# Who copies each group's turned x in the two feed-forward layers: VectorE or ScalarE

## The chip, the cores and the metric

The kernel runs on one core of one Trainium2 chip. The metric is device time in microseconds (us) for one execution. Five instruction streams run side by side on the core and meet only through semaphores: TensorE (PE, with its weight loads PEld), VectorE (DVE), ScalarE (ACT), GpSimd (POOL) and SyncE (SP), which here only issues DMAs.

## The reference, cut to what matters

The block is a macaron: half a feed-forward layer, attention, half a feed-forward layer again. The change touches the feed-forward layers alone.

```python
def _L0_ffn_ref(x, Wr, br, W1, b1, W2, b2):          # x: 16 x 256 x 128, 8 experts, DFF 512
    xt = x.reshape(-1, Hd)
    probs = softmax(xt @ Wr + br);  gate = max(probs);  idx = argmax(probs)
    h1 = maximum(einsum('th,ehf->etf', xt, W1) + b1[:, None, :], 0.0)
    ye = einsum('etf,efh->eth', h1, W2) + b2[:, None, :]
    y = einsum('te,eth->th', one_hot(idx), ye) * gate[:, None]

x = x + 0.5 * _L0_ffn_ref(_layernorm(x), ...)
x = x + _L0_attn_ref(_layernorm(x), ...)              # 16 heads of 64, rotary embedding
x = x + 0.5 * _L0_ffn_ref(_layernorm(x), ...)
```

Only the expert that the router chose for a token counts in the result.

## The kernel before, in words

The 4096 tokens stand as 32 tiles of 128 rows. A feed-forward layer (`n` is 0 for the first, 1 for the second) first sorts the normalised rows by expert: GpSimd scatters them to DRAM (`grouped_x`), so that 48 groups of 128 rows come out, each of one expert. The scatter is in two parts: groups 0 to 23 and 24 to 47 in the first layer, 0 to 31 and 32 to 47 in the second.

Then the groups are multiplied. For group j, with p = j % 2 and r = j % 4:

- SP loads the rows into `XG[r]` (L291).
- TensorE turns them, rows to columns, into PSUM bank 0 or 7 (`turn_x`, L335).
- VectorE copies the turned rows to SBUF, into `XT[p]` (`copy_x`, L797). In the second layer it also writes `token[j]` from the last column of `XG` (L799), and SP may load `XG[r]` anew only after that.
- ScalarE copies the expert's W1 into `W1_tile[p]` (`copy_w1`, L483).
- TensorE multiplies the two into bank 1+p (L358): the "W1 step".
- The bias and ReLU take bank 1+p to `HT`: VectorE does it for even groups (L787), ScalarE for odd ones (L492), four instructions each.
- TensorE multiplies `HT` by W2 (L374): the "W2 step".
- VectorE adds b2 (`add_b2`, L808). SP stores the result, or in the second layer GpSimd scatters it (L899).

All orders are written out by hand. TensorE's slot j is: W1 step of j, turn of j+2, W2 step of j-2. The W1 step of j waits for W1_tile, for `XT` and for the ReLU of j-2, which has to leave the bank. VectorE's tile j is: `copy_x` of j+2, ReLU of j if j is even, a register load of the next group's expert number (L774), `add_b2` of j-2, and then extra work. ScalarE's slot j is: `copy_w1` of j+2, ReLU of j if j is odd, a register load (L472).

The extra work on VectorE differs by stretch. In the first layer, tiles 0 to 31 have none. From tile 32 on, each tile adds one tile of finished results to X (`add_back`, L722) and measures it (`bn_stats`, L844, L854); this starts only when the gathers of GpSimd have landed. Ahead of tile 44 VectorE computes the next layer norm's factors (`norm_stats`, L538 to L547), with a square root on ScalarE between (`act_sqrt`, L440), which stands there behind the ReLU of group 45. In the second layer, tiles 0 to 17 carry the routing of the last eight token tiles (`route_late`), of which tile 12 reads PSUM bank 0 (`route_counts`, L624). TensorE's counts for it come in slot 12, and TensorE waits for that reading before the W1 step of 14. ScalarE has an exponential with a table load between its slots 11 and 12 (L451). GpSimd scatters the last eight token tiles between its scatters of results 18 to 25 (L878). Tiles 42 to 47 each carry four `add_back`.

Of the kernel before, what the change touches and what calls it, by code (L numbers as in the profile page):

```python
# [22 lines left out]
ALU = mybir.AluOpType  # L23
ACT = mybir.ActivationFunctionType
AX = mybir.AxisListType

P = 128
BATCH, SEQ, D = 16, 256, 128
HEADS, HEAD = 16, 64
EXPERTS, DFF = 8, 512  # L30
TILES = BATCH * SEQ // P
# [10 lines left out]
RING = 4  # L42
# [8 lines left out]
C_TOKEN = C_TIX + MAX_GROUPS  # L51
# [35 lines left out]
def macaron_kernel(nc, x, wq, wk, wv, wo, wr, br, w1, b1, w2, b2, consts, out):  # L87
# [11 lines left out]
    with ExitStack() as ctx:  # L99
        def sb(name, shape, dt=F32):  # L100
            return ctx.enter_context(nc.sbuf_tensor(name, shape, dt))
# [4 lines left out]
        bank = [ctx.enter_context(nc.psum_tensor(f"bank{n}", [P, 512], F32)) for n in range(8)]  # L106


        con = sb("con", [P, C_ALL])
# [28 lines left out]
        XG = sb("XG", [P, RING, D + 1])  # L138
        token = sb("token", [P, NG], U32)
        XT = sb("XT", [P, 2, P])  # L140
# [128 lines left out]
        LOGIT_BANK, X_BANK = 6, (0, 7)  # L269
# [3 lines left out]
        def tiles_of(n, part):  # L273
            return range(TOKENS[n][part], TOKENS[n][part + 1])
# [178 lines left out]
        def ffn_scalar(act, s, n):  # L453
            if n == 0:
                act_sqrt(act, of_part(0, 0), s.var_ready, 1, s.sqrt_ready)
                for g in range(TOKENS[0][1] // ROW):
                    turned_out(act, s, g)
                    if g == 1:
                        act.wait_ge(wr_spread, 1)
                        for k in range(2):  # L460
                            act.activation(Wr_all[:, k * 4 * P:(k + 1) * 4 * P], bank[(2, 7)[k]][:, :], ACT.Copy
                                           ).then_inc(wr_all_set, 1)
                act_sqrt(act, of_part(0, 1), s.var_ready, 2, s.sqrt_ready)
                exps(act, s, 0, 0)
                for g in range(TOKENS[0][1] // ROW, TILES // ROW):
                    turned_out(act, s, g)
                exps(act, s, 0, 1)

            experts = [act.alloc_register(f"act_f{n}_expert{r}") for r in range(RING)]

            def load_expert(q, r):
                act.reg_load(experts[r % RING], expert_of[0:1, bass.ds(q * RING + r, 1)])  # L472

            def expert(r):
                return act.snap(experts[r % RING], min_val=0, max_val=EXPERTS - 1)

            def copy_w1(q, r):

                j, p = q * RING + r, r % 2
                e = expert(r)  # L480
                if not (isinstance(j, int) and j < 2):
                    act.wait_ge(s.h_mm, j - 1)
                act.activation(W1_tile[:, p, :], W1[:, bass.ds(e * DFF, DFF)], ACT.Copy).then_inc(s.w1_set, 1)  # L483

            def relu(q, r):
                j, p = q * RING + r, r % 2
                e = expert(r)
                act.wait_ge(s.h_mm, j + 1)
                if not (isinstance(j, int) and j < RING):
                    act.wait_ge(s.y_mm, j - 3)  # L490
                for c in range(FC):
                    ins = act.activation(HT[:, r, c, :], bank[1 + p][:, c * P:(c + 1) * P], ACT.Relu,  # L492
                                         bias=b1_col[:, bass.ds(e * FC + c, 1)])
                ins.then_inc(s.ht_out_act, 1)

            def slot(q, r, w1=True, ahead=True):
                if w1:
                    copy_w1(q + (r + 2) // RING, (r + 2) % RING)
                if r % 2 == 1:
                    relu(q, r)  # L500
                if ahead:
                    load_expert(q + 1, r)

            act.wait_ge(s.routed, PARTS if n == 0 else 1)
            if n == 0:
                act.wait_ge(w1_in, 16)
            for r in range(RING):
                load_expert(0, r)
            copy_w1(0, 0)
            copy_w1(0, 1)  # L510
            for r in range(RING):
                slot(0, r)
                if n == 1 and r == 3:
                    act_sqrt(act, of_part(1, 1), s.var_ready, 2, s.sqrt_ready)
            if n == 0:
                with act.Fori(1, NG // RING - 1) as q:
                    for r in range(RING):
                        slot(q, r)
            else:
                for q in range(1, LAST_EARLY // RING - 1):  # L520
                    for r in range(RING):
                        slot(q, r)
                        if q * RING + r == 11:
                            exps(act, s, 1, 1)
                act.wait_ge(s.routed, PARTS)
                with act.Fori(LAST_EARLY // RING - 1, NG // RING - 1) as q:
                    for r in range(RING):
                        slot(q, r)
            q = NG // RING - 1
            for r in range(RING):  # L530
                if n == 0 and r == 2:
                    act_sqrt(act, slice(0, PT - RING), ln2_var, 1, ln2_sqrt)
                slot(q, r, w1=r < 2, ahead=False)
# [192 lines left out]
        def route_late(dve, s, j):  # L726

            last = range(TILES - QT, TILES)
            if j == 0:
                for t in last:  # L730
                    dve.bn_stats(stats[:, t, :], X[:, t, :]).then_inc(s.measured, 1)
                dve.wait_ge(s.measured, TILES)
                aggregate(dve, tiles_of(1, 1))
                norm_begin(dve, of_part(1, 1), s.var_ready)
            if j == 1:
                dots(dve, slice(TILES - 2, TILES - 1), TILES - 2)
            if j == 2:
                dots_sum(dve, TILES - 2, TILES - 2)
            if j == 3:
                dots(dve, slice(TILES - 1, TILES), TILES - 1)  # L740
            if j == 4:
                dots_sum(dve, TILES - 1, TILES - 1)
            if j == 5:
                norm_end(dve, of_part(1, 1), s.sqrt_ready, 2)
            if j == 6:
                dve.wait_ge(dot_sum, TILES)
                route_dots(dve, 1)
            if j == 7:
                route_best(dve, s, 1, 1)
            if j == 8:  # L750
                route_one_hot(dve, s, 1, 1)
            if j in (9, 10, 11, 15):
                first = TOKENS[1][1] + 2 * (9, 10, 11, 15).index(j)
                normalise(dve, s, range(first, first + 2))
            if j == 12:
                wide = len(tiles_of(1, 1)) * EXPERTS
                left = bank[X_BANK[0]][:, P:P + 2 * wide]
                route_counts(dve, s, 1, 1, left[:, 0:wide], left[:, wide:2 * wide])
            if j == 13:
                route_tiles(dve, s, 1, 1)  # L760
            if j == 14:
                route_places(dve, s, 1, 1)
            if j == 16:
                route_experts(dve, s, 1, 1)
            if j == 17:
                route_gate(dve, s, 1, 1)

        def multiply(dve, s, n):
# [21 lines left out]
                if ahead:  # L790
                    load_expert(q, r + 1)

            def copy_x(j, r):
                dve.wait_ge(s.xt_mm, j + 1)
                if not (isinstance(j, int) and j < 2):
                    dve.wait_ge(s.h_mm, j - 1)
                dve.tensor_copy(XT[:, r % 2, :], bank[X_BANK[r % 2]][:, 0:P]).then_inc(s.xt_out, 1)  # L797
                if n == 1:
                    dve.tensor_tensor(token[:, bass.ds(j, 1)], XG[:, r % RING, D:D + 1],  # L799
                                      con[:, bass.ds(C_TOKEN + TILES + j, 1)], ALU.min).then_inc(s.token_set, 1)  # L800

            def add_b2(j, r, rounds):

# [5 lines left out]
                                  ALU.add).then_inc(s.y_out, 1)  # L809

            load_expert(0, 0)
            for j in range(2):
                copy_x(j, j)
            for j in range(RING):
                copy_x(j + 2, j + 2)
                relu(0, j)
                if j >= 2:
                    add_b2(j - 2, j - 2, None)
                if n == 1:
                    route_late(dve, s, j)  # L820
# [1 line left out]
            last = NG // RING - 1  # L822

            def tile(q, r, ahead=True, more=True):
                if more:
                    copy_x(q * RING + r + 2, r + 2)
                relu(q, r, ahead)
                add_b2(q * RING + r - 2, (r - 2) % RING, None if isinstance(q, int) and q == 1 and r < 2
                       else q if r >= 2 else q - 1)
# [25 lines left out]
            else:  # L855
# [5 lines left out]
                for q in range(LAST_EARLY // RING, last + 1):  # L861
                    for r in range(RING):
                        j = q * RING + r
# [670 lines left out]
```

## Time and profile before

| | us |
|---|---|
| median of 3 runs | 998.89 |
| lowest, highest | 997.22, 1000.02 |
| the profiled execution | 995.51 |
| its span in the trace | 993.7 |
| mean granted TensorE clock | 0.964 of full speed |
| first feed-forward layer, group stage | about 64 to 168 |
| attention | about 169 to 872 |
| second feed-forward layer, group stage | about 872 to 980 |

The time of an execution holds 1.8 us beside the span. In all views a time is from the start of the span. A bracket at the end of a row names how long the engine sat idle before it, and who ended the idle time. Ends of matmuls are modelled, so an instruction that follows a matmul can start a little before the matmul's recorded end.

### The profile page before, as it was taken

The page shows a single profiled execution, that of the slowest core. Times are in us where ns is not written, and L with a number is a line of the kernel's source. Part 1 is how long each engine was busy: PE and PEld are TensorE (multiplying, and loading weights), DVE is VectorE, ACT ScalarE, POOL GpSimd, SP SyncE. Part 2 cuts the span into 40 slices and gives each one's busy share as a digit, 9 for nine tenths or more (in the row PEclk, how much of TensorE's full clock was granted, in tenths as well). Part 3 has the DMA queues.
Part 4 walks back from the last instruction along what each step waited for, and adds up shares of the span by engine and source line. Part 5 has one row for each costly group of instructions (what it writes and reads, how often), then busy time and mean ns, then how long its engine had stood idle before and what let it go on. Part 6 is the DMA issues. An engine that isn't in the chain of part 4 may idle for free.

```text
span 993.7 us, 22974 instructions
## 1 busy us (share of the span) xinstructions
PE 890.2 (90%) x6369; PEld 670.5 (67%) x6370; DVE 692.0 (70%) x1827; ACT 602.2 (61%) x1823; POOL 361.7 (36%) x406
## 2 busy tenths in 40 slices
PE   4549996889999999999999999999999999889793
PEld 3549986656666666666666666666666666579793
DVE  6636665747878678676766767767687898688454
ACT  2125653656666667767676677676677767656351
POOL 0375230662323232332332333232332377425642
PEclk9569998999999999999999999999999999999897
DMA  9962231322121212211212212212211132112235
GB/s 296 303 154 79 83 86 30 92 69 53 44 53 42 53 43 53 53 48 48 51 44 53 53 45 51 50 46 53 53 48 48 44 80 67 48 47 71 70 91 162
DMA packets 79548, 73.44 MB, mean 74 GB/s; under 512 B 13664, under 2 KB 57728, under 8 KB 79488
## 3 DMA queue, kind: packets, MB, share of 16 engines
q1 hardware_dynamic: 74880, 63.30, 24.9%
q0 software_dynamic: 4608, 9.46, 3.2%
q8 instruction: 22, 0.36, 0.2%
q14 instruction: 38, 0.31, 0.1%
HBM read 20.24 MB, written 18.92 MB: 39 GB/s over the span
## 4 chain that ended last, share of the span: by engine, by line
PE 70%; DVE 8%; issue 7%; POOL 5%; ACT 4%; DMA 4%; DVEq 1%; SPq 0%; ACTq 0%; POOLq 0%
PE bank L987 13%; PE bank L978 12%; PE bank L1005 12%; PE bank L961 8%; PE bank L358 6%; PE bank L374 6%; PE bank L1013 4%; PE bank L967 4%; PE bank L995 3%; POOL XN L915 2%; POOL grouped_x L878 2%; ACT E L1123 1%; DVE X L722 1%; POOL qk L1369 1%; ACT w_raw L1116 1%
## 5 line engine op out<-in xcount | busy, mean ns | idle before, releaser
L1369 POOL TENSOR_TENSOR qk<-qk,w_raw 128x512 f32<-128x512 f32 x128 | 163.4, 1277 | 462.0 <-DMA w_raw<-rot_w 461.9
L1123 ACT ACTIVATE E<-bank,negmax 128x256 f32<-128x256 f32 x512 | 238.6, 479 | 11.7 <-DVE negmax L1210 10.6
L1210 DVE TENSOR_REDUCE negmax<-bank 128x2 f32<-128x512 f32 x256 | 164.0, 682 | 64.2 <-PE bank L978 63.5
L987 PE MATMUL bank<-con,E 128*128 128x128 f32 x1024 | 164.4, 283 | 12.9 <-ACT ET L1116 1.6
L987 PEld LDWEIGHTS bank<-con,E 128*128 128x128 f32 x1024 | 107.2, 140 | 92.5 <-issue 92.1
L978 PE MATMUL bank<-qk 64*128 64x256 f32 x1024 | 145.2, 402 | 2.3 <-POOL qk L1369 2.3
L1203 DVE TENSOR_TENSOR qk<-bank,con 128x512 f32<-128x512 f32 x128 | 87.7, 686 | 82.5 <-PE bank L961 81.1
L978 PEld LDWEIGHTS bank<-qk 64*128 64x128 f32 x1024 | 88.1, 186 | 56.6 <-issue 37.1
L1116 ACT ACTIVATE ET<-bank 128x512 f32<-128x512 f32 x128 | 76.7, 599 | 77.6 <-PE bank L987 77.5
L1116 ACT ACTIVATE w_raw<-bank 128x512 f32<-128x512 f32 x128 | 76.8, 600 | 76.8 <-PE bank L987 75.4
L483 ACT ACTIVATE W_tile<-W 128x512 f32 x96 | 60.2, 629 | 103.9 <-PE bank L358 93.6
L358 PE MATMUL bank<-XT,W_tile 128*128 128x128 f32 x768 | 106.3, 283 | 10.4 <-DVE shared L787 9.7
L1123 ACT ACTIVATION_READ_ACCUMULATOR E<-bank,negmax 128x1 f32 x512 | 108.6, 212 | 0.0
L358 PEld LDWEIGHTS bank<-XT,W_tile 128*128 128x128 f32 x768 | 97.0, 198 | 13.2 <-issue 7.1
L374 PE MATMUL bank<-W,shared 128*128 x768 | 103.8, 280 | 0.4 <-DVE Y L808 0.3
L374 PEld LDWEIGHTS bank<-W,shared 128*128 128x128 f32 x768 | 95.4, 196 | 0.9 <-issue 0.8
L1204 DVE TENSOR_TENSOR rot_w<-bank,con 128x512 f32<-128x512 f32 x128 | 87.0, 679 | 0.0
L961 PE MATMUL bank<-xT_hi,w_hi 128*128 128x256 f32 x256 | 84.1, 329 | 1.7 <-DVE xT_lo L1194 0.9
L878 POOL DMA_INDIRECT grouped_x<-XN,place x64 | 65.3, 1021 | 54.8 <-DVE place L658 37.4
L1013 PE MATMUL bank<-shared,Wo 128*128 128x256 f32 x256 | 76.6, 381 | 0.3 <-DVE shared L1221 0.3
L961 PE MATMUL bank<-xT_lo,w_hi 128*128 128x256 f32 x256 | 72.7, 284 | 0.0
L961 PE MATMUL bank<-xT_hi,w_lo 128*128 128x256 f32 x256 | 71.8, 280 | 0.0
(125 smaller groups left out, 1431.5 us busy)
## 6 DMA issues: line engine op xcount, KB each, us to landing
w_raw<-rot_w SPq DMA_DIRECT2D x512, 64.0 KB
XG<-grouped_x SPq DMA_DIRECT2D x48, 64.5 KB
grouped_x<-blank SPq DMA_DIRECT2D x2, 1536.0 KB, 11.1
XG<-grouped_x SPq DMA_DIRECT2D x48, 64.0 KB, 1.9
grouped_y<-Y SPq DMA_DIRECT2D x48, 64.0 KB, 1.5
grouped_x<-blank SPq DMA_DIRECT2D x1, 2064.0 KB, 20.6
X<-in_x SPq DMA_DIRECT2D x4, 512.0 KB, 7.2
W<-in_w SPq DMA_DIRECT2D x1, 2048.0 KB, 13.6
```

The lines of the kernel that those rows point to most:

```text
L358: mm = pe.matmul(bank[1 + p][:, c * P:(c + 1) * P], W1_tile[:, p, c * P:(c + 1) * P], XT[:, p, :], start=True, stop=True)
L374: mm = pe.matmul(bank[5 + p][:, 0:D], HT[:, (r - 2) % RING, c, :], W2[:, bass.ds(e2 * (FC * D) + c * D, D)], start=(c == 0), stop=(c == FC ...
L961: mm = pe.matmul(bank[P_BANK][:, kind * SEQ:(kind + 1) * SEQ], ws[:, 2 * kind + half, cols], xs[:, :], start=(a == 0), stop=(a == 2))
L978: mm = pe.matmul(bank[2 * p + x][:, t * SEQ:(t + 1) * SEQ], qk[rows, j, 0, t * P:(t + 1) * P], qk[rows, j, 1, :], start=True, stop=True)
L987: mm = pe.transpose(bank[T_BANK][:, kt * SEQ + t * P:kt * SEQ + (t + 1) * P], E[:, g % 2, x, t, kt * P:(kt + 1) * P], ident)
L1005: mm = pe.matmul(bank[PV_BANK][HEAD * x:HEAD * x + HEAD, 0:SEQ], V[:, half, kt, i * HEAD:(i + 1) * HEAD], ET[g % 2][:, x, kt * SEQ:(kt + 1 ...
L1013: mm = pe.matmul(bank[WO_BANK][:, 0:SEQ], Wo[:, g, :], OT[:, g, :], start=(g == 0), stop=(g == NP - 1))
L1116: act.activation(ET[g % 2][:, x, :], bank[T_BANK][:, :], ACT.Copy).then_inc(et_set, 1)
L1123: ins = act.activation(E[:, p, x, t, :], bank[2 * p + x][:, t * SEQ:(t + 1) * SEQ], ACT.Exp, bias=negmax[:, p, x, t:t + 1], accum_out=tota ...
L1203: dve.tensor_tensor(qk[:, j, :, :].rearrange("p k s -> p (k s)"), bank[P_BANK][:, :], cos_t, ALU.mult)
L1210: dve.tensor_reduce(negmax[:, p, x, :], bank[2 * p + x][:, :].rearrange("p (t s) -> p t s", t=QT), AX.X, ALU.max, negate=True).then_inc(ma ...
L1369: pool.tensor_tensor(pair, pair, w_raw[:, g % 2, :], ALU.add).then_inc(qk_set, 1)
```

## The change

`copy_x` leaves VectorE and becomes a ScalarE `activation` with the function Copy. In each of ScalarE's slots it stands behind `copy_w1` of the same group and ahead of the ReLU. Its two waits (the turn has been made, the W1 step of two groups before is done) go with it. At the start of a layer the order on ScalarE is now W1 copy 0, x copy 0, W1 copy 1, x copy 1. On VectorE `take_token` remains in the second layer, with the wait for the turn. VectorE gets one new wait: in tile 12 of the second layer it waits for the x copy of group 14 before it reads bank 0, which that copy reads too.

```diff
+            def copy_x(j, p):
+                act.wait_ge(s.xt_mm, j + 1)
+                if not (isinstance(j, int) and j < 2):
+                    act.wait_ge(s.h_mm, j - 1)
+                act.activation(XT[:, p, :], bank[X_BANK[p]][:, 0:P], ACT.Copy).then_inc(s.xt_out, 1)
@@ ffn_scalar
             def slot(q, r, w1=True, ahead=True):
                 if w1:
                     copy_w1(q + (r + 2) // RING, (r + 2) % RING)
+                    copy_x(q * RING + r + 2, r % 2)
                 if r % 2 == 1:
                     relu(q, r)
...
-            copy_w1(0, 0)
-            copy_w1(0, 1)
+            for r in range(2):
+                copy_w1(0, r)
+                copy_x(r, r)
@@ route_late
             if j == 12:
+                dve.wait_ge(s.xt_out, 15)
@@ multiply (VectorE)
-            def copy_x(j, r):
+            def take_token(j, r):
                 dve.wait_ge(s.xt_mm, j + 1)
-                if not (isinstance(j, int) and j < 2):
-                    dve.wait_ge(s.h_mm, j - 1)
-                dve.tensor_copy(XT[:, r % 2, :], bank[X_BANK[r % 2]][:, 0:P]).then_inc(s.xt_out, 1)
-                if n == 1:
-                    dve.tensor_tensor(token[:, bass.ds(j, 1)], ...).then_inc(s.token_set, 1)
+                dve.tensor_tensor(token[:, j:j + 1], ...).then_inc(s.token_set, 1)
...
             def tile(q, r, ahead=True, more=True):
-                if more:
-                    copy_x(q * RING + r + 2, r + 2)
+                if more and n == 1:
+                    take_token(q * RING + r + 2, r + 2)
```

Three places show it in the instruction streams. Names of semaphores: `xt_mm` counts turns, `h_mm` W1 steps, `y_mm` W2 steps, `f0` and `f1` are the layers. "ISA" and REGISTER_ALU rows are register arithmetic of the sequencer.

The first is VectorE in the first layer, in the loop with `add_back`, an odd tile. Before:

```order
L844 BN_STATS stats<-X 128x6
L794 REGISTER_ALU
L796 REGISTER_ALU [waits f0_xt_mm]
L797 COPY XT<-bank 128x128 [waits f0_h_mm]
L774 ISA
L774 TENSOR_LOAD expert_of
L808 ISA [waits f0_y_stored3,f0_y_mm]
```

The same place after:

```order
L852 BN_STATS stats<-X 128x6
L783 ISA
L783 TENSOR_LOAD expert_of
L814 ISA [waits f0_y_stored3,f0_y_mm]
L814 TENSOR_TENSOR Y<-bank,b_all 128x128
```

The copy and two register steps with two waits are gone; the register load of the expert number now follows the measuring at once.

The second is ScalarE in the loop of the first layer, an odd slot. Before:

```order
L483 ISA [waits f0_h_mm]
L483 ACTIVATE W_tile<-W 128x512
L490 REGISTER_ALU [waits f0_h_mm]
L492 ISA [waits f0_y_mm]
L492 ACTIVATE shared<-bank,b_col 128x128
```

The same place after:

```order
L489 ISA [waits f0_h_mm]
L489 ACTIVATE W_tile<-W 128x512
L478 REGISTER_ALU
L481 ACTIVATE XT<-bank 128x128 [waits f0_h_mm,f0_xt_mm]
L496 REGISTER_ALU [waits f0_h_mm]
L498 ISA [waits f0_y_mm]
```

The x copy, with its wait for the turn, now stands between the W1 copy and the odd group's ReLU.

The third is VectorE in tile 12 of the second layer, where it reads the counts from bank 0. Before:

```order
L808 TENSOR_TENSOR Y<-bank,b_all 128x128
L624 COPY R<-bank 128x64 [waits f1_ranked]
L625 COPY R<-bank 128x64 [waits dve_step]
L797 COPY XT<-bank 128x128 [waits f1_h_mm,f1_xt_mm]
L799 TENSOR_TENSOR token<-XG,con 128x1
```

After:

```order
L814 TENSOR_TENSOR Y<-bank,b_all 128x128
L632 COPY R<-bank 128x64 [waits f1_ranked,f1_xt_out]
L633 COPY R<-bank 128x64 [waits dve_step]
L805 TENSOR_TENSOR token<-XG,con 128x1 [waits f1_xt_mm]
L783 TENSOR_LOAD expert_of
```

The reading of bank 0 now also waits for ScalarE's x copy, and the token row has taken over the wait for the turn.

## Rows read from the trace of the kernel before

**Rows 1.** The page, part 1: busy us (share of the span), instructions.
```profile
PE 890.2 (90%) x6369; PEld 670.5 (67%) x6370; DVE 692.0 (70%) x1827; ACT 602.2 (61%) x1823; POOL 361.7 (36%) x406
```

**Rows 2.** What ended TensorE's idle time before the W1 step, L358 (us, times).
```profile
  DVE shared L787: 12.8, 16
  DVE XT L797: 0.4, 1
```

**Rows 3.** The chain that ended last, in order of time: one group where TensorE binds.
```profile
100.29 0.89 PE bank L374 x8
...
101.18 0.89 PE bank L358 x8
102.08 0.11 PE bank L335
```

**Rows 4.** The same chain in tiles 37 and 38: start, length, what.
```profile
140.47 0.06 DVE stats L844
...
140.68 0.06 DVE XT L797
...
140.77 0.31 DVEq L774
...
142.24 0.06 DVE stats L844
...
142.70 0.08 DVE shared L787
```

**Rows 5.** Timeline, TensorE: W1 steps of groups 34 and 42.
```profile
130.67 1.16 PE L358 MATMUL bank<-XT,W_tile 128*128 128x128 f32 x8 [1.05 <-DVE shared L787]
...
148.13 1.16 PE L358 MATMUL bank<-XT,W_tile 128*128 128x128 f32 x8 [0.15 <-DVE shared L787]
```

**Rows 6.** Timeline: from the square root to the W1 step of group 46.
```profile
156.82 1.28 ACT L440 ACT_TABLE_LOAD   x1
...
159.50 0.29 DVE L797 COPY XT<-bank 128x128 f32<-128x128 f32 x1
...
161.45 2.04 PE L358 MATMUL bank<-XT,W_tile 128*128 128x128 f32 x8 [5.44 <-DVE shared L787]
```

**Rows 7.** Groups by form: ScalarE's copies out of PSUM, 512 and 256 wide (busy, mean ns).
```profile
L1116 ACT ACTIVATE ET<-bank 128x512 f32<-128x512 f32 x128 | 76.7, 599 | 77.6 <-PE bank L987 77.5
...
L1111 ACT ACTIVATE shared<-bank 128x256 f32<-128x256 f32 x128 | 49.1, 384 | 32.6 <-PE bank L1005 32.1
```

**Rows 8.** Timeline where TensorE binds: ScalarE's odd slot, TensorE's next odd W1 step.
```profile
102.21 0.63 ACT L483 ACTIVATE W_tile<-W 128x512 f32 x1 [1.27 <-PE bank L358]
...
102.74 1.13 ACT L492 ACTIVATE shared<-bank,b_col 128x128 f32<-128x128 f32 x4
...
104.81 1.06 PE L358 MATMUL bank<-XT,W_tile 128*128 128x128 f32 x8
```

**Rows 9.** Timeline, second layer: W1 steps of groups 2, 10 and 18.
```profile
875.94 1.13 PE L358 MATMUL bank<-XT,W_tile 128*128 128x128 f32 x8 [0.57 <-DVE shared L787]
...
893.24 1.13 PE L358 MATMUL bank<-XT,W_tile 128*128 128x128 f32 x8 [0.26 <-DVE shared L787]
...
909.46 1.13 PE L358 MATMUL bank<-XT,W_tile 128*128 128x128 f32 x8 [0.41 <-DVE shared L787]
```

**Rows 10.** Timeline: ScalarE's table load ahead of slot 12, VectorE reading the counts.
```profile
898.08 1.28 ACT L451 ACT_TABLE_LOAD   x1
...
900.23 0.22 DVE L624 COPY R<-bank 128x64 f32<-128x64 f32 x1
```

**Rows 11.** Timeline: GpSimd's scatter of result 18; TensorE's turn of group 32.
```profile
916.50 0.96 POOL L899 DMA_INDIRECT results<-Y,token  x1 [0.38 <-DVE Y L808]
...
939.86 0.47 PE L335 MATMUL bank<-con,XG 128*128 128x128 f32 x1 [6.52 <-DMA XG<-grouped_x]
```

**Rows 12.** Timeline: VectorE's x copy of group 47; result 44 leaves.
```profile
973.31 0.28 DVE L797 COPY XT<-bank 128x128 f32<-128x128 f32 x1
...
976.41 1.09 POOL L899 DMA_INDIRECT results<-Y,token  x1 [1.19 <-DVE Y L808]
```

More of the change, by code:

```diff
@@ L791, in relu @@
                     load_expert(q, r + 1)
-            def copy_x(j, r):
+            def take_token(j, r):
                 dve.wait_ge(s.xt_mm, j + 1)
-                if not (isinstance(j, int) and j < 2):
-                    dve.wait_ge(s.h_mm, j - 1)
-                dve.tensor_copy(XT[:, r % 2, :], bank[X_BANK[r % 2]][:, 0:P]).then_inc(s.xt_out, 1)
-                if n == 1:
-                    dve.tensor_tensor(token[:, bass.ds(j, 1)], XG[:, r % RING, D:D + 1],
-                                      con[:, bass.ds(C_TOKEN + TILES + j, 1)], ALU.min).then_inc(s.token_set, 1)
+                dve.tensor_tensor(token[:, j:j + 1], XG[:, r % RING, D:D + 1],
+                                  con[:, C_TOKEN + TILES + j:C_TOKEN + TILES + j + 1], ALU.min).then_inc(s.token_set, 1)
             def add_b2(j, r, rounds):
@@ L811, in multiply @@
             load_expert(0, 0)
-            for j in range(2):
-                copy_x(j, j)
+            if n == 1:
+                for j in range(2):
+                    take_token(j, j)
             for j in range(RING):
-                copy_x(j + 2, j + 2)
+                if n == 1:
+                    take_token(j + 2, j + 2)
                 relu(0, j)
```

## The prediction, written before the changed kernel ran

> **What bounds the kernel now.** I read the page's busy shares first, then the idle time ahead of TensorE's W1 step by who ended it, then the chain of waits stretch by stretch. TensorE is busy 90% of the span, VectorE 70% [rows 1]. As an average that says that VectorE does not matter. The waits say where it does: TensorE sat idle 12.8 us ahead of W1 steps until a VectorE ReLU was done, 16 times, but only 0.4 us until an x copy was done [rows 2]. So nobody waits for the copy itself. It counts where it stands ahead of a ReLU on a VectorE that is late.
>
> Where TensorE binds, the chain gives the pace: 0.89 for a W1 step, 0.11 for a turn, 0.89 for a W2 step, so 1.89 us per group, 15.1 per eight [rows 3]. There VectorE waits for TensorE, and a shorter VectorE is worth nothing. Against that pace three stretches are slower.
>
> - First layer, from the W1 step of 34 to that of 42: 148.13 - 130.67 = 17.46 us for eight groups [rows 5]. Excess 2.3.
> - Second layer, from 2 to 10: 893.24 - 875.94 = 17.30 [rows 9]. Excess 2.2.
> - Second layer, from 10 to 18: 909.46 - 893.24 = 16.22 [rows 9]. Excess 1.1. Some 0.4 of it is TensorE's own counting in slot 12, by my estimate from the timeline, so 0.7 can go.
>
> The excess is the most that the change can give in each.
>
> **What a copy costs VectorE.** In the loop of the first layer the odd tile goes from the measuring at 140.47 to the copy at 140.68, and the register load comes at 140.77. The even tile goes from the measuring at 142.24 to the ReLU at 142.70 [rows 4]. Without the copy and its register steps, the load can follow the measuring as it now follows the copy, 0.09 behind it, so an odd tile gives back 0.21. In the even tile half of the 0.46 goes, 0.23 to 0.25. I take 0.45 for a pair of tiles. The low bound is an odd tile that gives nothing, because the 0.31 of the register load is what stands ahead of the b2 add; then a pair gives 0.24. The high bound is the copy's recorded 0.29 each time, 0.58 a pair [rows 6].
>
> **What a copy costs ScalarE.** The trace has no 128-wide copy on ScalarE. The nearest rows are 599 ns for 512 columns and 384 ns for 256 [rows 7]: 0.84 ns a column, which leads to 0.28 us for 128. Its bounds are 0.1 (nearly all overlapped) and 0.38 (no shorter than the 256-wide one). I take 0.28, since the line through two rows of the same operation leads there. Where TensorE binds, an odd slot runs 102.21 to 102.74 for the W1 copy and then 1.13 of ReLU, to 103.87; TensorE's next odd W1 step starts at 104.81 [rows 8]. The cover is 0.94 us, and 0.28 leaves 0.66. The x copy itself would be done at about 103.0 and is wanted at 104.81. Per pair of slots ScalarE has 2 x 0.53 + 1.13 = 2.19 us of work, with two copies 2.75, against TensorE's 3.79. So I cost the copies at nothing where ScalarE has only its normal work.
>
> A rule of the Trainium skill can be weighed here: the page "ScalarE: Activation LUTs", section "What ACT_TABLE_LOAD costs", gives an ACTIVATE without pointer operands 186 ns plus 0.833 ns per column. By it the copy would be an estimated 0.29 us, and the cover 0.65 instead of 0.66.
>
> **First layer.** The stretch begins when gathered rows land; VectorE's tile 32 then starts with a copy and goes on to the ReLU, and that first copy gives 0.30 at once (about the recorded 0.29, [rows 6]). To the ReLU of 40, which the W1 step of 42 waits for, there are four more pairs: 4 x 0.45 = 1.8. Sum 2.1. It stays under the ceiling of 2.3. The gathers hang on result 23, which is made while TensorE binds, so the start does not move. Behind it stands the square root. On ScalarE it is behind the ReLU of 45, which now has the copy of 47 ahead of it: the table load at 156.82 loses 0.28 against its forerunners. On VectorE the copy at 159.50 between the norm and the ReLU of 44 is gone: 0.28 back, and TensorE's W1 step of 46 follows that ReLU [rows 6]. The two cancel. First layer: **2.1 us**.
>
> **Second layer, to group 32.** From W1 step 2 to 10 VectorE sheds eight copies. Four even ones give 0.24 each, and of the odd ones some meet the register load, so I take 0.2 for them: 1.8. At the layer's start ScalarE does W1 copy 0 and then x copy 0, on the path, which I charge 0.1. Net 1.7. From 10 to 18 two of the copies stand before waits for TensorE and are worth nothing; the other six lie ahead of late ReLUs, of which I count 0.5 against the ceiling of 0.7. In tile 12 the new wait bites a little: ScalarE's slot 12 begins only after the table load of 1.28 at 898.08 and the exponential, so x copy 14 is done about 0.5 us later than the 900.23 at which VectorE now reads bank 0 [rows 10]. VectorE waits about as long for the next W2 step there today, so I cost it at nothing; if that cover is gone it costs up to 0.5. Then result 18: its ReLU has the copy ahead of it, 0.2. GpSimd's scatters run back to back from 916.50, and TensorE's turn of 32 at 939.86 ends a wait for them [rows 11], so this gain passes through: 1.7 + 0.5 + 0.2 = **2.4 us**. TensorE's idle time ahead of that turn stays the same, as both of its ends move.
>
> **The end.** The token of 43 stands behind its copy and frees SP to fetch results for VectorE's `add_back`; without the copy that comes earlier by a copy's worth, about 0.25. Then VectorE is late through tiles 43 to 46, where three copies (45, 46 and 47, the last at 973.31) stand ahead of result 44, which GpSimd sends out at 976.41 [rows 12]. Three times 0.2 is 0.6. Sum 0.85, say **0.8 us**.
>
> **The sum** is 2.1 + 2.4 + 0.8 = 5.3 us off the profiled execution's 995.51, to 990.2. That execution lay 3.4 us under the median of the runs, 998.89. Against the median the forecast is 998.89 - 5.3 = **993.6 us**.
>
> **The rivals.**
>
> *Odd tiles give nothing.* The register load of 0.31 stands ahead of each b2 add and may set the pace by itself. For it: it comes in each odd tile of the late stretches. Against it: it starts 0.09 behind the copy, not beside it [rows 4]. First layer 0.3 + 4 x 0.24 = 1.3, second 1.2, end 0.4: 2.9 us, so 996.0. Chance 0.14.
>
> *The second layer's gain is swallowed at group 32.* TensorE waits 6.52 us there [rows 11]. If the scatters are held by something that does not move, the 2.4 us turn into a longer wait: 996.0. Against it is that the first scatter's idle time was ended by VectorE's result. Chance 0.09.
>
> *Nothing comes.* TensorE's 90% is the bound, VectorE's 70% is not [rows 1], and time is taken only off an engine with slack: 998.9. Against it stand the 12.8 us of [rows 2]. Chance 0.06. The Trainium skill says so as a rule, on the page "Perfetto Trace Analysis", section "Identifying the Most-Contended Engine": optimise the engine with the highest occupancy first.
>
> *ScalarE becomes the bound, and it is slower.* The place is every pair of groups where TensorE binds. It decides once 2.19 us plus two copies pass 3.79, that is from 0.80 us per copy. At 1.0, for waits that the traces do not show, each pair costs 0.4, and some 30 pairs 12 us: 1011. The rows give 0.28, far below. Chance 0.04.
>
> *More than I count.* The ceilings all reached (2.3 + 2.2 + 0.7) and 1.5 at the end: 6.7 us, so 992.2. Chance 0.06.
>
> **How the numbers follow.** The forecast has 0.61. About 0.3% (3 us) is what a measurement of this kernel can tell from no change. The forecast, the case above it and a part of the two at 996.0 lie below 995.9: faster 0.76. The rest of those two and the case of nothing: same 0.19. Slower has 0.05, ScalarE's 0.04 and a little for what I do not see. The range goes from 991.3, just under the ceilings' 992.2 for the runs' own spread, to 997.6, above both cases at 996.0. It leaves out nothing coming and ScalarE binding.
>
> **What would show it.** In the profile after: W1 steps 34 to 42 in some 15.6 us, and 2 to 10 in some 15.6; the idle time until L787's ReLU near the 5.4 that the square root costs; a ScalarE copy of 128 columns near 0.28; the late copies of [rows 12] gone, and result 44 sent out some 0.8 us sooner behind the turn of 32. I am wrong if TensorE waits for XT more than once or twice, if ScalarE's odd ReLU ends its idle time, or if the wait ahead of turn 32 has grown.

## The result, and the profile after

| | before | after |
|---|---|---|
| median, us | 999.37 | 996.50 |
| lowest, highest | 995.55, 1000.47 | 994.28, 998.47 |
| executions | 20 | 20 |
| the profiled execution | 995.51 | 994.28 |
| its span | 993.7 | 992.5 |

The ratio of the medians is 0.9978, with a 95% interval of 0.9969 to 0.9988. In a second comparison, on chip 9, the same two kernels gave 0.9962 (0.9950 to 0.9975). So the change gains 2.2 us in the first and 3.8 us in the second, and the forecast was 5.3.

The two spans can't be subtracted. The profiled execution of before was a low one, and its attention, between the W1 step of group 46 in the first layer and the W1 step of group 0 in the second, took 711.7 us, where that of after took 713.6. The change touches nothing in the attention itself, and over the kernels of this study the stretch took anything from 711.5 to 715.3. So I compare stretches between starts of W1 steps.

TensorE's timeline of after, W1 steps of groups 34, 42 and 46 (columns as in [rows 5]); it answers to [rows 5] and [rows 6].

```profile
131.63 1.16 PE L358 MATMUL bank<-XT,W_tile 128*128 128x128 f32 x8 [0.89 <-DVE shared L796]
...
148.03 1.16 PE L358 MATMUL bank<-XT,W_tile 128*128 128x128 f32 x8
...
161.11 2.04 PE L358 MATMUL bank<-XT,W_tile 128*128 128x128 f32 x8 [5.20 <-DVE shared L796]
```

The same view in the second layer, W1 steps of 2, 10 and 18, the turn of 32 and the W1 step of 44; it answers to [rows 9] and [rows 11].

```profile
877.48 1.13 PE L358 MATMUL bank<-XT,W_tile 128*128 128x128 f32 x8 [0.53 <-DVE shared L796]
...
894.06 1.13 PE L358 MATMUL bank<-XT,W_tile 128*128 128x128 f32 x8 [0.44 <-DVE shared L796]
...
910.42 1.13 PE L358 MATMUL bank<-XT,W_tile 128*128 128x128 f32 x8 [0.39 <-DVE shared L796]
...
940.88 0.47 PE L335 MATMUL bank<-con,XG 128*128 128x128 f32 x1 [6.59 <-DMA XG<-grouped_x]
...
968.19 1.06 PE L358 MATMUL bank<-XT,W_tile 128*128 128x128 f32 x8
```

The differences of these starts, beside the forecast's terms (all in us; the W1 step of 44 started at 968.54 before):

| stretch | before | after | difference | forecast |
|---|---|---|---|---|
| first layer, 34 to 42 | 17.46 | 16.40 | -1.06 | -1.8 |
| first layer, 42 to 46, the square root | 13.32 | 13.08 | -0.24 | 0 |
| second layer, 2 to 10 | 17.30 | 16.58 | -0.72 | -1.7 |
| second layer, 10 to 18 | 16.22 | 16.36 | +0.14 | -0.5 |
| W1 step of 44 to the span's end | 25.16 | 24.31 | -0.85 | -0.8 |

These add up to -2.7 us, about what the medians say. Other kernels that run the same instructions in a stretch show how far such a difference can be trusted. The stretch 34 to 42 took 17.45 in a second kernel with the copy on VectorE there (`second_only`), and 16.40 to 16.47 in five with it on ScalarE. The stretch 2 to 10 took 17.50 in a second one with the copy on VectorE (`first_only`), and 16.38 to 16.59 in five with it on ScalarE. The stretch 10 to 18 says less: 16.22 and 16.39 with the copy on VectorE, 16.36, 16.29, 16.29, 16.28 and once 15.93 with it on ScalarE.

Two stretches that differ more are not the change's. The first W1 step starts at 64.67 before and 65.59 after, behind a wait for the gathered rows; the kernels of this study start it anywhere from 64.67 to 67.97. And from the W1 step of 31 to that of 32 in the second layer before took 3.62 and after 2.40, but the kernels of this study, with the copy on either engine, lie anywhere from 2.40 to 3.63 there.

The page's busy line of after, which answers to [rows 1]:

```profile
PE 890.1 (90%) x6369; PEld 670.6 (68%) x6370; DVE 669.5 (67%) x1731; ACT 618.2 (62%) x1919; POOL 361.2 (36%) x406
```

VectorE is rid of 96 instructions and 22.5 us of busy time; ScalarE has 96 more, and only 16 us more. The view of the tile `XT` of after: how long the copy takes on ScalarE (ns: least, median, most), and what TensorE's W1 step waited for (us, times). It answers to [rows 2] and [rows 7].

```profile
L481 ACT ACTIVATE XT<-bank x96: 257/259/301, 65.0 to 971.8; 128x128 f32<-128x128 f32 x96
...
  DVE shared L796: 10.1, 10
...
  ACT W_tile L489: 1.6, 3
  ACT XT L481: 0.4, 1
```

TensorE's idle time ahead of W1 steps until a VectorE ReLU fell from 12.8 us to 10.1, of which the square root alone is 5.20. The x copy was waited for once, at the start of the second layer, for 0.40 us where it was 0.37 before.

### The profile page after: what moved, and what is told of

Read it like the earlier page. It is cut to its first block, busy times and chain, and to the rows that moved or that the text cites. A ratio compares the mean times of both kernels' runs of the same rounds, so it can differ in the third digit from the quotient of the medians.

```text
span 992.5 us, 23001 instructions
## 1 busy us (share of the span) xinstructions
PE 890.1 (90%) x6369; PEld 670.6 (68%) x6370; DVE 669.5 (67%) x1731; ACT 618.2 (62%) x1919; POOL 361.2 (36%) x406
## 4 chain that ended last, share of the span: by engine, by line
PE 71%; DVE 8%; issue 6%; POOL 5%; DMA 4%; ACT 4%; DVEq 1%; SPq 0%; ACTq 0%; POOLq 0%
PE bank L995 13%; PE bank L986 12%; PE bank L1013 12%; PE bank L969 8%; PE bank L358 6%; PE bank L374 6%; PE bank L1021 4%; PE bank L975 4%; PE bank L1003 3%; POOL XN L923 2%; POOL grouped_x L886 2%; ACT E L1131 1%; DVE X L730 1%; POOL qk L1377 1%; ACT w_raw L1124 1%
## 5 line engine op out<-in xcount | busy, mean ns | idle before, releaser
L358 PE MATMUL bank<-XT,W_tile 128*128 128x128 f32 x768 | 106.6, 284 | 8.7 <-DVE shared L796 8.2
L358 PEld LDWEIGHTS bank<-XT,W_tile 128*128 128x128 f32 x768 | 97.6, 199 | 10.8 <-issue 7.1
L796 DVE TENSOR_SCALAR shared<-bank,b_col 128x128 f32<-128x128 f32 x192 | 54.1, 344 | 33.0 <-PE bank L358 27.1
```

Of the source, the lines that this page charges most:

```text
L358: mm = pe.matmul(bank[1 + p][:, c * P:(c + 1) * P], W1_tile[:, p, c * P:(c + 1) * P], XT[:, p, :], start=True, stop=True)
```

## The experiments

In the recorded expectations, theory T says that VectorE, where it is late, is paced by the steps of its own sequencer (waits, register arithmetic, the register load of the expert number), so that most of a copy's execution lay beside them and only a part of it comes back. Rival S says that VectorE gave back what was forecast, and that ScalarE's new work took some of it away. Rival F says that the forecast's sizes are right and that the granted clock took the rest. F falls by the traces alone: over 34 to 42 and over 2 to 10 the granted clock was 1.00 of full speed in both kernels, and the stretches are still 16.40 and 16.58 long, not 15.6.

**One layer at a time.** The ScalarE copy is kept in one layer; in the other VectorE has its copy again.

```diff
-                    copy_x(q * RING + r + 2, r % 2)
+                    if n == 0:                        # first_only; second_only has n == 1
+                        copy_x(q * RING + r + 2, r % 2)
```

> The change in the first layer alone. Theory T (the pace of VectorE behind a self-wait is set by its sequencer's register steps and the 0.31 us register load, so that most of a copy of 0.2 was hidden there): W1 steps 34 to 42 again in 16.4 us as in the changed kernel (17.46 before), W1 step 46 about 1.3 us nearer to W1 step 0; time 1.0 to 1.4 us under before. Rival F (the forecast's sizes are right and the granted clock took the rest): 34 to 42 in 15.6, time 2.1 under before. The shares of the two layers should add up to the whole change's 2 to 3 us.

> The change in the second layer alone. Theory T: W1 steps 2 to 10 in 16.6 us (17.30 before) and 10 to 18 no shorter than 16.2; the end gives 0.9 more; time 1.2 to 1.8 us under before. Rival F: 3.2 us under before.

Measured: first layer alone 0.9994 (0.9985 to 1.0002), second alone 0.9984 (0.9973 to 0.9994). In us: -0.6 and -1.6, together the -2.2 of the change in its first comparison. The stretches separate well: with the first layer alone, 34 to 42 takes 16.47 (after: 16.40) and 2 to 10 takes 17.50 (before: 17.30); with the second alone they take 17.45 and 16.38. The first layer gained less than the 1.0 to 1.4 that T expected, within its interval. Both layers fell short of their terms, so the fault is not in one place.

**A spare copy on VectorE.** ScalarE's copy stays, and VectorE copies 128 columns of bank 4 into an unused tile where the x copy stood, but without the two waits for TensorE. In `before_spare` VectorE has its own x copy and the spare one behind it.

```diff
+            def spare(j, r):
...
+                dve.wait_ge(spare_done, j - 3 + n * (NG - 2))
+                dve.tensor_copy(scrap[:, r % 2, :], bank[4][:, 0:P]).then_inc(spare_done, 1)
...
             def tile(q, r, ahead=True, more=True):
+                if more:
+                    spare(q * RING + r + 2, r)
```

> The changed kernel with a copy of the same size (128x128 out of PSUM into a scratch tile) left on VectorE in each tile, behind one wait that never blocks. ScalarE does the real one. If the place on ScalarE costs nothing (theory T), this kernel is at before's time within 0.5 us. Rival S (the copy on ScalarE delays TensorE, which ate half the gain): slower than before by 2 to 3 us, since then only the harm of the change is left.

> The kernel before with one more copy of the same size on VectorE in each tile. It doubles the suspected cost. If each copy cost VectorE 0.22 wherever it is late (the forecast's step), the doubled one adds what the removed one was thought to give, 5 us. Theory T: the first copy lay partly in the shadow of the sequencer's steps and the second no longer does, so the second costs clearly more than removing the first gave: 4 to 7 us slower, against 2 to 3 gained.

Measured: 0.9982 (0.9970 to 0.9994) and 1.0032 (1.0022 to 1.0041). With both the ScalarE copy and one more copy on VectorE, the kernel is still 1.8 us faster than before. If ScalarE's side took time away, as S has it, this kernel should be slower than before. S falls. T had expected before's time within 0.5 us and missed as well: the spare copy, which does not wait for TensorE, costs less than the x copy did. In 34 to 42 the kernel needs 16.81, 0.41 more than after and 0.65 less than before. From the measuring to the b2 add its four odd tiles take 0.84 to 0.87, no more than after's 0.84 to 0.86 and 1.12: a copy's execution costs nothing there. The even tiles take 0.04 to 0.10 more each, and in one of them the b2 add comes 0.30 later behind the ReLU. In 2 to 10 it needs 17.22, so the execution of a copy alone takes 0.64 of the gain of 0.72 back. An additional copy on before costs 3.2 us, so copies are not free on VectorE either. That is below the 4 to 7 that T expected and below the 5 of the forecast's step, and it does not show T's point that a second copy costs clearly more than removing the first gave; 92 of them at 3.2 us are 0.035 us each, at a recorded 0.27.

**Without the odd tile's register load.** In an odd tile VectorE no longer loads the expert number of the next, even group; it is loaded once per register at the start, so that later even groups get the biases of a wrong expert. That leaves out 44 of the 96 register loads, and nothing else that is timed.

```diff
-                if ahead:
+                if ahead and p == 0:
                     load_expert(q, r + 1)
```

> The kernel before; VectorE's register load of the expert number is left out in odd tiles, so that even groups get the bias of an expert loaded at the start (that part of the result is left out). Theory T: odd tiles lose the 0.31 load and go from the measuring to the b2 add in about 0.6 instead of 0.91 us; some 2 to 3 us under before.

> The changed kernel with the same register loads left out (the same part of the result is left out). Theory T: with no load between, the odd tile goes from the measuring to the b2 add in 0.4 to 0.5 us, TensorE binds in the stretch 34 to 42 (15.4 us), and the time is 4 to 5 us under before. If the register load had nothing to do with it (rival F), leaving it out changes the time by no more than 0.5 us.

Measured: 0.9979 (0.9969 to 0.9988) and 0.9935 (0.9922 to 0.9949). 34 to 42 takes 15.88 and 15.30; 2 to 10 takes 16.61 and 15.71. The load's steps alone were worth as much as the copy. T had expected 2 to 3 and 4 to 5 us off the time; it was 2.1 and 6.5.

VectorE's timeline of the kernel after without the load, an odd tile:

```profile
135.19 0.29 DVE L853 BATCH_NORM_STATS2 stats<-X  x1
135.48 0.29 DVE L814 TENSOR_TENSOR Y<-bank,b_all 128x128 f32<-128x128 f32 x1
```

The same tile of before without the load:

```profile
135.04 0.29 DVE L845 BATCH_NORM_STATS2 stats<-X  x1
135.25 0.27 DVE L797 COPY XT<-bank 128x128 f32<-128x128 f32 x1
135.52 0.29 DVE L808 TENSOR_TENSOR Y<-bank,b_all 128x128 f32<-128x128 f32 x1
```

And of the changed kernel itself:

```profile
140.88 0.29 DVE L852 BATCH_NORM_STATS2 stats<-X  x1
141.72 0.29 DVE L814 TENSOR_TENSOR Y<-bank,b_all 128x128 f32<-128x128 f32 x1 [0.55 <-issue]
```

From the start of the measuring to the start of the b2 add, over the odd tiles of these loops, in before, after, `before_noload` and `after_noload`:

| | x copy on VectorE | x copy on ScalarE |
|---|---|---|
| with the register load | 0.90 to 0.92 | 0.84 to 0.86, once 1.12 |
| without it | 0.45 to 0.48 | 0.29, 0.29, 0.29 and 0.37 |

A copy that goes gives back about 0.06 while the load is there, and once it is gone 0.16 to 0.19 in three tiles and 0.08 in one. The 0.06 is an upper figure: the first odd tile, 0.86 here, took 0.91 to 0.93 in the four other kernels with the same loop, which is before's 0.91. Together with the spare copy's 0.84 to 0.87 this settles the odd tile: while the load is there, the copy's execution is hidden beside it. In the whole stretch 34 to 42 the copy was worth no more without the load (0.58) than with it (1.06), as 15.30 is close to TensorE's own pace of 15.1; in 2 to 10 it was worth 0.90, not 0.72.

**The load moved into a wait.** Nothing is left out here: the odd tile's load is issued where VectorE waits for its own last instruction anyway, inside `add_back` or the routing.

```diff
-                if ahead:
+                if ahead and p == 0:
                     load_expert(q, r + 1)
+                elif ahead:
+                    pending.append(lambda: load_expert(q, r + 1))
...
         def link(eng, ins):
             ins.then_inc(dve_step, 1)
             steps[0] += 1
+            run_pending()
             eng.wait_ge(dve_step, steps[0])
```

> The kernel before; in odd tiles the register load moves behind the tile's first self-wait producer (behind add_back or behind the first linked routing step), where the sequencer waits anyhow. Nothing is left out. Theory T: 1.5 to 2.5 us under before. Rival F: the same as before.

> The changed kernel with the register load of odd tiles moved in the same way. Theory T: what the copy's removal could not give comes out now: stretch 34 to 42 at 15.6 us or less, 4 to 5 us under before. Rival F: no better than the changed kernel, 2 to 3 us under before.

Measured: 0.9985 (0.9973 to 0.9998) and 0.9952 (0.9939 to 0.9966), so 3.3 us between the two, against 2.2 to 3.8 for the copy's move alone. 34 to 42 takes 16.32 and 15.43, 2 to 10 takes 16.74 and 15.92. The copy's move is worth 0.89 in the first and 0.82 in the second. VectorE's timeline of after with the moved load, two of the four odd tiles:

```profile
134.87 0.29 DVE L863 BATCH_NORM_STATS2 stats<-X  x1
135.16 0.29 DVE L823 TENSOR_TENSOR Y<-bank,b_all 128x128 f32<-128x128 f32 x1
...
142.60 0.29 DVE L863 BATCH_NORM_STATS2 stats<-X  x1
142.89 0.29 DVE L823 TENSOR_TENSOR Y<-bank,b_all 128x128 f32<-128x128 f32 x1
```

The load is still executed, but beside a wait, and these odd tiles show the 0.29 of the kernel without it; the other two took 0.66 and 0.39, the 0.66 where after has its 1.12. The wait does not hide the load wholly: in the tile of 134.87, from `add_back` to the next measuring it is 0.64, where after has 0.49.

**The changed kernel again, and its new wait in tile 12.** `after_bank3` puts the counts of tile 12 into bank 3, so that VectorE no longer has to wait for ScalarE's copy there.

```diff
-                    rank(pe, s, 1, 1, X_BANK[0], X_BANK[0], P)
+                    rank(pe, s, 1, 1, 3, 3, P)
...
             if j == 12:
-                dve.wait_ge(s.xt_out, 15)
                 wide = len(tiles_of(1, 1)) * EXPERTS
-                left = bank[X_BANK[0]][:, P:P + 2 * wide]
+                left = bank[3][:, P:P + 2 * wide]
```

> The changed kernel once more, for a second trace and more runs beside the same kernel before. Both theories: 2 to 3 us under before (theory T: the change is worth 2.7 us by its stretches). In the trace theory T expects W1 steps 34 to 42 in 16.4 us and 2 to 10 in 16.4 to 16.7 again, whatever the total; if luck in one execution had made these numbers, they would move by more than 0.4.

> The changed kernel; the counts of tile 12 in the second layer go to PSUM bank 3, so that VectorE's new wait for the x copy of group 14 is not needed and is gone. If the new wait is what kept W1 steps 10 to 18 from gaining (16.36 us against 16.22 before), they now take 15.9 or less and the time falls by 0.4 to 0.6. If theory T alone holds (the wait lies in the shadow of a wait for TensorE), nothing changes: within 0.2.

Measured: 0.9962 (0.9950 to 0.9975) and 0.9964 (0.9952 to 0.9976), and 10 to 18 takes 16.29 in both. The wait costs nothing in time.

**The square root one slot earlier.** ScalarE's square root with its table load stands ahead of the ReLU of 45, not behind it.

```diff
-                if n == 0 and r == 2:
+                if n == 0 and r == 1:
                     act_sqrt(act, slice(0, PT - RING), ln2_var, 1, ln2_sqrt)
```

> The changed kernel; ScalarE's square root between the layers stands one slot earlier, ahead of the W1 and x copies of 47 and the ReLU of 45. It tests the term that the forecast set at zero (copy of 47 ahead of the square root costs 0.28, copy of 46 off VectorE gives 0.28), and what the wait is worth: the table load no longer waits for the ReLU of 45. Expected: W1 step 45 to 46 shorter by 2 to 3 us (TensorE's idle time ahead of 46 from 5.2 to about 2.5), 2 to 3 us under the changed kernel.

Measured: 0.9926 (0.9907 to 0.9944), some 3.6 us less than the changed kernel on the same chip by the ratios, 3.1 by the medians; 2 to 3 were expected. Its timeline on ScalarE, VectorE and TensorE:

```profile
154.06 1.28 ACT L440 ACT_TABLE_LOAD   x1
...
155.60 0.23 DVE L551 RECIPROCAL ln<-ln 128x12 f32<-128x12 f32 x1 [1.21 <-ACT ln L440]
...
158.29 1.66 PE L358 MATMUL bank<-XT,W_tile 128*128 128x128 f32 x8 [2.27 <-DVE shared L796]
```

VectorE waits 1.21 us for the root where the changed kernel waits 4.13, and TensorE's 5.20 become 2.27. 42 to 46 takes 10.15, not 13.08, so 2.9 us of it stand in this stretch.

**All of it together.** `best` is the changed kernel with the moved load, the earlier square root and the counts in bank 3.

> The changed kernel with the moved register load, the counts in bank 3 and the earlier square root, all together. Theory T: the parts lie in different stretches and add up: 7 to 8 us under before. If they share a later wait, less than 6.

Measured: 0.9912 (0.9894 to 0.9930), median 988.69 beside 998.34 of before. That is 8.8 us by the ratio, where the change alone gave 3.8 in the same session. The rest is not the copy's: most of it is the earlier square root, and the moved load has a part. 34 to 42 takes 15.42, 42 to 46 takes 10.02, 2 to 10 takes 15.90. It is the fastest version here; over the earlier root alone it has 1.4 us by the ratios, with intervals that overlap.

## Why the prediction was wrong, step by step

**The step that failed** is the one on what a copy costs VectorE: "an odd tile gives back 0.21", and 0.45 for a pair. The runs showed 0.06 or less for the odd tile and 0.22 for a pair. The low bound named there, "an odd tile that gives nothing", is what came. The rows of before were read rightly: without the copy the load does follow the measuring at once. But it then takes longer. The chain of waits of after, in the first odd tile of the loop (start, length, what; it answers to [rows 4]):

```profile
132.43 0.09 DVE stats L852
...
132.55 0.44 DVEq L783
...
133.29 0.13 DVE Y L814
...
134.05 0.07 DVE stats L852
...
134.35 0.08 DVE shared L796
```

The load started 0.12 behind the measuring and not 0.30, and lasted 0.44 and not 0.31; it ended at 0.56 behind the measuring, where in [rows 4] it ends at 0.61. So 0.05 came back, not 0.21. I took a duration from a row in which the load lay beside a running copy, and set it where nothing like that lies. The third odd tile has the same form, with a load of 0.43. In the second the load ended 0.46 behind the measuring, where before it was 0.62, but an idle 0.41 stood behind it (last section). The fourth, with a load of 0.34, went from 0.90 to 0.85. Why the load is longer in some tiles is not shown; that the copy's time is hidden beside it is shown by the kernels without the load and with the spare copy.

**The even tile** gave 0.16 and not 0.23 to 0.25. Measuring to ReLU was 0.46 before and is 0.30 after (134.05 to 134.35 above), and where a loop turns over ahead of the ReLU (L845 in the chain of after) it is 0.96 and 0.81, and 0.71 and 0.60. I had taken half of the 0.46; what stays are the ReLU's own register steps and its wait. A pair therefore gives 0.22 at best, half of what I took. Over the whole stretch: from the measuring at 131.47 to that at 148.56 before, and from 132.43 to 148.47 after, the even tiles give 0.58 of 1.05, the odd ones nothing (3.64 and 3.67, with the one of 1.12), and the other 0.5 comes from between the b2 add and `add_back`, where before spends 0.65 once and 0.37 once and after 0.25 to 0.27 each time. Most of that 0.5 is an idle gap of before that no row explains (last section). So of the 1.05 only the 0.58 is shown to be the copies'; a gap gives the most of the rest.

**The first copy at tile 32** was set at 0.30. From the landing of the gathered rows to the ReLU it was 0.67 before and is 0.51 after, so it gave 0.16 at its own place, not 0.30. At TensorE it can't be seen: from the W1 step of 0 to that of 34 it is 66.04 after and 66.0 before, as the landing itself varies more than that.

**The second layer, 2 to 10**, gave 0.72 for eight copies, not 1.7. A copy's worth there depends on what stands ahead of it. Timeline of VectorE before, two even tiles:

```profile
878.96 0.28 DVE L797 COPY XT<-bank 128x128 f32<-128x128 f32 x1
...
879.22 1.12 DVE L787 TENSOR_SCALAR shared<-bank,b_col 128x128 f32<-128x128 f32 x4
...
891.69 0.29 DVE L797 COPY XT<-bank 128x128 f32<-128x128 f32 x1
...
891.97 1.13 DVE L787 TENSOR_SCALAR shared<-bank,b_col 128x128 f32<-128x128 f32 x4
```

The same two tiles after, where the token row stands in the copy's place:

```profile
880.39 0.15 DVE L805 TENSOR_TENSOR token<-XG,con 128x1 uint32<-128x1 f32 x1
880.46 1.12 DVE L796 TENSOR_SCALAR shared<-bank,b_col 128x128 f32<-128x128 f32 x4
...
892.51 0.16 DVE L805 TENSOR_TENSOR token<-XG,con 128x1 uint32<-128x1 f32 x1
892.79 1.13 DVE L796 TENSOR_SCALAR shared<-bank,b_col 128x128 f32<-128x128 f32 x4
```

Behind a VectorE operation of 1.28 us the sequencer is ahead, the token row and the ReLU follow at once, and 0.26 became 0.07: all of a copy's 0.2. Behind short dependent operations, each with a wait for the one before, it is not ahead: 0.28 before, 0.28 after, and the copy's 0.2 lay beside steps that are still there. An odd tile behind such operations gives nothing either, as the register load stands there. Timeline of VectorE, before:

```profile
890.20 0.29 DVE L797 COPY XT<-bank 128x128 f32<-128x128 f32 x1
...
890.83 0.29 DVE L808 TENSOR_TENSOR Y<-bank,b_all 128x128 f32<-128x128 f32 x1 [0.27 <-issue]
```

And after:

```profile
891.03 0.16 DVE L805 TENSOR_TENSOR token<-XG,con 128x1 uint32<-128x1 f32 x1
...
891.65 0.29 DVE L814 TENSOR_TENSOR Y<-bank,b_all 128x128 f32<-128x128 f32 x1 [0.46 <-issue]
```

Four of the eight copies stand behind long operations, and that part, 877.75 to 886.33 before and 879.18 to 886.97 after, gives 0.79. The part with the short ones, from there to the ReLU of 8, is 0.18 longer after. This is read from the two traces; no run here takes the waits for VectorE's own results out. I had charged each copy with its place in the order and not with the time for which it alone held the engine.

**From 10 to 18** I counted 0.5. It was 16.22 before, and 16.36 and 16.29 after. As the same instructions ranged from 15.93 to 16.36, what the copies give there is not shown; it is under 0.5. Most of them lie in the second kind of place, or ahead of waits for TensorE.

**Result 18 and group 32.** The scatter of result 18 came 0.1 us sooner behind the W1 step of 18, not 0.2: 7.04 by [rows 9] and [rows 11], 6.94 after, and at TensorE's turn of 32 even that can't be seen (30.40 and 30.46 behind the W1 step of 18).

```profile
917.36 0.97 POOL L907 DMA_INDIRECT results<-Y,token  x1 [0.74 <-DVE Y L814]
```

What I said of passing through held: TensorE's wait there is 6.59, before 6.52 [rows 11], so what the stretches ahead gave was not swallowed.

**ScalarE's copy** was sized well. The median is 259 ns against 0.28, and beside its neighbours it costs less, 0.15 from its start to the ReLU's. ScalarE's timeline of after, an odd slot:

```profile
135.38 0.26 ACT L481 ACTIVATE XT<-bank 128x128 f32<-128x128 f32 x1
135.53 1.14 ACT L498 ACTIVATE shared<-bank,b_col 128x128 f32<-128x128 f32 x4
```

TensorE never waited for ScalarE's odd ReLU, and the spare copy showed that ScalarE's side costs nothing, so the rival of ScalarE as the bound did not come. An estimate of 0.29 us by the Trainium skill, page "ScalarE: Activation LUTs", section "What ACT_TABLE_LOAD costs", is 0.03 above the median measured; the measurement decides.

**The square root** was to cancel: one copy fewer on VectorE, one more on ScalarE. It gave 0.24. The table load starts 8.86 behind the W1 step of 42, where it was 8.69 in [rows 5] and [rows 6], so ScalarE's copy holds it up by 0.17 and not by 0.28. On VectorE the last instruction of the norm and the ReLU of 44 start 0.53 apart, where it was 0.95, so 0.42 came back and not 0.28.

**The new wait in tile 12** was costed at nothing, and costs nothing. It does hold up the reading of bank 0, by 0.2: the reading starts 0.42 behind the b2 add, 0.20 before and 0.21 in `after_bank3`. VectorE then still waits 0.55 for TensorE.

**The end** was right: 0.8 forecast, 0.85 measured. The x copies of [rows 12] are gone, and result 44 leaves 6.95 us behind the W1 step of 44, where it was 7.87. Both terms are there: the first `add_back` of tile 42 starts 0.39 sooner against that W1 step (forecast 0.25), and from it to result 44 it is 0.53 less (forecast 0.6). Behind the turn of 32, by which the forecast named its sign, result 44 comes 2.3 sooner and not 0.8, as the stretch from 31 to 32, which varies, lies between.

```profile
975.14 1.09 POOL L907 DMA_INDIRECT results<-Y,token  x1 [1.20 <-DVE Y L814]
```

**The rivals.** The one that came is "Odd tiles give nothing", at 2.9 us and a chance of 0.14, beside the 2.2 and 3.8 measured. Its mechanism is the one shown in the first layer. In the second it is the register load in the odd tiles and, as far as the traces show, the waits for VectorE's own results in the even ones, which the rival did not name. My argument against it, that the load starts 0.09 behind the copy and not beside it, was true and beside the point. The rival with the same time of 996.0, a gain swallowed at group 32, did not come: the wait there did not grow. "Nothing comes" did not come either: TensorE had 90% and VectorE 70%, and work taken off VectorE alone, in `before_noload`, gained 2.1 us. The prediction put a rule of the Trainium skill beside that rival, page "Perfetto Trace Analysis", section "Identifying the Most-Contended Engine", to take the engine with the highest occupancy first. It read the rule wrongly: for TensorE the same section judges headroom by the share of peak arithmetic and the busy share of the weight loads, not by that of the matmuls. Here the weight loads had 67%, VectorE 70% [rows 1], so by that share the rule does not speak for this rival.

## What to carry to other kernels

Before you credit a removed instruction with its duration, look at what the engine's sequencer does beside it: register arithmetic, register loads and waits for the engine's own last result go on while the engine executes, and when the instruction goes they stand in the open. So a copy of 0.27 us was worth 0.06 at most ahead of a register load, 0.10 to 0.16 ahead of register steps, nothing behind short operations that each wait for the one before, and 0.2 behind one long operation. Cost such an edit by start-to-start distances of places in the same trace that lack the instruction, and look for the sequencer's own steps to move into waits: in two stretches that gave another 1.0 and 0.7 us, about as much as the copy. And before you read a difference of a few tenths off two traces, look whether the same instructions take the same time in a third.

## What the runs showed of the hardware that was not expected

A register load from SBUF on VectorE has no fixed length. Its median is 305 ns in both kernels, but the longest was 570 before and is 1150 after. The register load's line in the view of the source line, of before:

```profile
L774 DVEq TENSOR_LOAD <-expert_of x96: 297/305/570, 53.8 to 974.0; - x96
```

And of after:

```profile
L783 DVEq TENSOR_LOAD <-expert_of x96: 298/305/1150, 53.0 to 973.6; - x96
```

Directly behind the measuring it took 0.44, 0.34, 0.43 and 0.34 in the four odd tiles of after. What stretches it was not tried.

There is also a gap of about 0.4 us with nothing in it that the profile shows, once in this stretch of each of the two kernels. The chain of waits of after, in the second odd tile:

```profile
136.35 0.34 DVEq L783
136.68 0.41 issue
...
137.35 0.12 DVE Y L814
```

Before has one of 0.43 in the first odd tile, ahead of `add_back`'s first instruction. The one of after makes the odd tile of 1.12, and it returned at the same instruction in `first_only` (1.13) and in the second trace of the changed kernel (1.12). That of before returned in `second_only`, whose first layer is the same (0.64 and 0.65 from the b2 add to `add_back`). In `before_noload` and `before_hide` this distance is 0.27. So the gap belongs to a place in the program and moves when the program changes; what it is stays open.
